# Wider copies into the stacks of a causal attention, its accumulator in the PSUM ring, and part of the scaling on ScalarE

### Which function is being tuned?

```python
# L0: full attention, 32-wide queries and keys, gamma*out + x
attn = softmax(einsum('bnm,bmj->bnj', Q, K)); out = einsum('bcj,bij->bci', V, attn); x = gamma*out + x
# L1 and L3: group norm (32 groups), then full attention over 256 channels, output projection, + x
scores = einsum('bci,bcj->bij', q, k) * c**-0.5; attn = softmax(scores); x = x + conv1x1(attn . v, wo, bo)
# L2: layer norm, causal attention with 8 heads of 32 that share one key and one value head, feed-forward
x_ln = ln(xs); q = (x_ln @ wq) * 32**-0.5; k, v = split(x_ln @ wkv)
sim = where(causal, -max, q . k); out = softmax(sim) . v @ wo
av = ln(out + xs); ff = gelu(ln(ln(av) @ w1 + b1)) @ w2 + b2; x = ff + av
```

### What does the change do?

The stacks of an image are filled by three groups of 12 copies instead of eight: the first group writes both head groups and 512 queries at once (four stacks), the others both head groups and 256 queries. The maxima and the shift of block k + 1, instead of k + 2, are made during block k, for k of 3 and more, within its first two thirds. The accumulator becomes a unit of the ring, which now has eight banks. In the layers L1 and L3 ScalarE, not VectorE, multiplies the probabilities by the inverted sums. The strings of the order of all five engines are new.

```diff
-RING = 7
+RING = 8
-SCALED_BY = ["dve"] * len(FULL)
+SCALED_BY = ["dve" if l == "L0" else "act" for l, b in FULL]
...
 def fills(k, places):
-    ahead = max_events(k + 2) + [("shift", k + 2)] if k + 2 < K else []
     if k == 0:
-        ahead = [("xn", 1)] + ahead
+        ahead = [("xn", 1)] + max_events(2) + [("shift", 2)]
     elif k == 1:
-        ahead = [("q2", 1)] + ahead[:2] + [("kv", 1)] + ahead[2:] + [("vt", 1)]
-    out = evenly(ahead, 0, places) if ahead else []
+        ahead = [("q2", 1)] + max_events(3) + [("shift", 3), ("kv", 1)]
+    elif k == 2:
+        ahead = [("vt", 1)]
+    else:
+        ahead = max_events(k + 1) + [("shift", k + 1)] if k + 1 < K else []
+    out = evenly(ahead, 0, places if k < 3 else 2 * places // 3) if ahead else []
...
-        qs = shared("qs", [P, STACKS, 4, QUARTER], r_s, F32R)
+        qs = shared("qs", [P, HG, 4, 2 * QUARTER], r_s, F32R)
...
-        ring = ctx.enter_context(nc.psum_tensor("ring", [P, RING + 1, HALF], F32))
-        acc = ring[:, RING, :]
+        ring = ctx.enter_context(nc.psum_tensor("ring", [P, RING, HALF], F32))
...
-            def stacks(b, k):
-                hg, qi = BLOCKS[k]
-                wait_read(sp, f"C{b}.q2{qi // 2}")
-                if k >= STACKS:
-                    wait_filled(sp, causal_name(b, last_exp[k - STACKS]))
-                for g, src in enumerate((q2[0], q2[0], q2[1])):
-                    for a in range(4):
-                        sp.dma_start(qs[DH * g:DH * (g + 1), k % STACKS, a, :].bitcast(F32),
-                                     src[DH * a:DH * (a + 1), hg, token_quarter(qi)].bitcast(F32)
-                                     ).then_inc(stack_in[k % STACKS], 16)
-                    yield
+            def stacks(b, q0, n):
+                wait_read(sp, f"C{b}.q2{q0 // 2}")
+                if q0:
+                    wait_filled(sp, causal_name(b, last_exp[HG * (q0 - 1) - 1]))
+                elif b:
+                    wait_filled(sp, causal_name(b - 1, last_exp[K - 1]))
+                at = (q0 % 2) * QUARTER
+                for a in range(4):
+                    for g, src in enumerate((q2[0], q2[0], q2[1])):
+                        sp.dma_start(qs[DH * g:DH * (g + 1), :, a, at:at + n].bitcast(F32),
+                                     src[DH * a:DH * (a + 1), :, q0 * QUARTER:q0 * QUARTER + n].bitcast(F32)
+                                     ).then_inc(stack_in[q0 // 2 + q0 % 2], 16)
+                    if a % 2:
+                        yield
...
             def causal_chain():
                 for b in range(B):
-                    for k in range(STACKS):
-                        yield from stacks(b, k)
-                    yield from shifts(b, 0)
-                    yield from shifts(b, 1)
-                    for k in range(2, K):
+                    yield from stacks(b, 0, HALF)
+                    for k in range(K):
                         yield from shifts(b, k)
-                        if k + 2 >= STACKS and k + 2 < K:
-                            yield from stacks(b, k + 2)
+                        if k == 3 or k == 5:
+                            yield from stacks(b, k // 2 + 1, QUARTER)
...
             def causal_values(b, e):
                 if jt == 0:
-                    if b or k:
-                        wait_read(pe, f"C{b}.o{k - 1}" if k else f"C{b - 1}.o{K - 1}")
+                    open_unit(name)
                     wait_read(pe, f"C{b}.vt{BLOCKS[k][1] // 2}")
+                acc = slot(name)[:, 0, :]
```

More of the change, by code:

```diff
@@ L36 @@
         ("L3", 2), ("L3", 3)]
-SCALED_BY = ["dve"] * len(FULL)
+SCALED_BY = ["dve" if l == "L0" else "act" for l, b in FULL]
 ORDER = {
     "PE": (
[L45 to L56, removed]
-    "ACT": (
[L58 to L63, removed]
-    "DVE": (
[L65 to L72, removed]
@@ new lines @@
+        "0F2eF60F2Fe50F2h5F02F46FFF0F24Fg02FFF3F50h2FFF30FFF75F135F0F2460F24F60F24FFF5F02F47FFF0Fc460FFF17FFFdf0F2F0e"
+        "h2F0F4g2F04F62Faaef0h4FfFcgacFf6Fac02Ffeegaegbe61cCdeFFahcCegaCF2F4haacCh4a4caCFgFFfc0ghabC7ecCegFFbdCeFbdag"
+        "bhgCCd5CbChc4F61g3F1Ff3Cbf5dC1fd0fhFc3f0dfFC3h5hFa3C7aCFfFdCFag3FafCa5a2ehFa46acCFeaFFfeC2CFaC50cC4fFCgFFaC2"
+        "eCa6FcFdhCFaChf3F0FC5dCh0CF5F3CCh0gF24FCh02F46FFF0Fh24Fg07FgcFF3FCaf057FcFF0eg7FaFF7acbe6afF2aec6a6fcaF4Fdag"
+        "ce0fchf25hCab3F5habCdhbC2F5eac0fCF2e5FFaFcaC4gcaF6dcd0cCFe62eCaFheFgCFae6caF4b1g3eFFF17FFF1hCCfChC3cfFbfCbf5"
@@ new lines @@
+        "dC5ac4gFab2gFe6eC24acg3CFaC52egFC46FcaecC40gbFdfFgbFd6CFac20egCF2C4gFCFaCFdC6eF02gC4aFCcFfFga1CdC6FhFFaCcC6F"
+        "0eCFC2Ce6aF1F35FCh13F50Fhc35FFghF0F2Ceg4F02FgFF3F0fc5h4FFF0cfhd0bFhFFfcae7gcageca6Fe2acf6a2FfCga4F2hgaCehaC4"
+        "20gecFeCg2e0eFcCe6ca3fFhg02hCdFaCFdfFahC2eaFge0f2aFh57FFF2F057FFF20FFF5hCCbCdC5hacFaCcaaCcaaehc5a4cC0FgfcCeC"
+        "0fcCegcFeCcge0cgdfCdf53hfCCaCdCh5CFh0dC5dFCa3c0fhFC3fC7aFdCFfCFbC3CFCh5c0F3Ch5FFF0Fc36f0FFbcF3Cg5FFFac46afF2"
+        "0f6F2F0efhc4g4h2F0egegcd0fF2hegae2Ffahf07cCdfFFabcCegaCF1adFddChdddCdaf35hchbCF3a2aCFFfdaFeCf3afhafF50ccCCdC"
@@ new lines @@
+        "cC5gaFFdaCFcaaCcgaegcaaC27eabCaCFdbCdfaFcCFeacheacCeagfCCcCaCgCaeCcCagehCcChaCeChCCChaCbhahgC02F460F2F4602F4"
+        "6F02F46FFF0F24F60FFF1F357FFF07FFF"),
+    "ACT": (
+        "FFFFCFFFFFCCFFCCFFCCFFFFCFFFFFCFFFFFFFFFFFFFFFFFFFFFFFFFFFFCFFFFFFFCCFFFCCFFFFFFFCFCFCCCCCFFCCFFCCCCCCCCCFFF"
+        "CCCCCFCCCCCCCCCCCFFCFFFFFFFCFCFFCCFFFCCFFCFFFCFCCCCFFFCFFCFCCCCFFFFCCCFFFCCCCCCCFFFCCFFFCCFFCFFFFCFFFCFCCCFF"
+        "FCFCCFFCCFFCCFCFCCFFCFCFFCCFCCFCCCCFFFCFFFFCFCCCCFFCFCFFFCCCCFFFCFCFFFCCCCFCFCFCCFCFFFFFCFCCFFFCFFFCCCFFFCCC"
+        "FFCFCFFFCCCFFFCFCCCCCFFFCCCFCFFCCFFCFFFCFFFFCCCFCFFFCCCFFFFCCCCCCCFCFFFCFCCFCCFFFCCCCFFFCFCFFCFFCCCFFFCFCCCC"
+        "CFFCCFFFFFFFFFFFCCCCFCCCCFCFCFCCCCCCFCFFCCFFCFCCCCFCFFCCCFFCCFFCFFCCCCCFFFFCFFCFFFFCFCCCCFFCCFFFFFFFFCFCFCCF"
+        "FCFCCFFCFCFFCCFCCCCCCCCCCCFFCFCCFFFCCCCCCFCFCCFFCCCCCCFCCCCCCCCCCCCCCCCCCCCCCCCCCCCCCCFFFFFFFFFFFFFFFFFFFFFF"
+        "FFFFFFFFFF"),
@@ new lines @@
+    "DVE": (
+        "CFFFFCFFFFFFCCFFCCFFCCFCFFFFFCFFFFFCFFFFFFFFFFFFFFFFFFFFFFFFFFFFFCCFCFFFFCCFCCFCCFFFCFFFFCFCCCFFCCCCCFFFFFCC"
+        "CCCFCCCCCCCCFFFCCCCCCCCCFCCCCCFFCCCCCCCCCCCFCCCCFFCFCFCFFFCFCCFFFCCCCFCFCCCCCFCCFCCCFCFFCCFCFCCFCCFCCFCCFCCC"
+        "FCFFCCCFCCCCCCCCFFFCCFCFFFFFCCCCFFFCCCCFCCCFCFFCFFCCFCFFCFFFCCCFCCCCCFFCCCFFFFFCCCCFFFFCCCCCFFFCCCCCFFCFCCCC"
+        "CCCFFCCCCCCCCFFCCFFCCCCFCCCFCCFCCFCCCFCCCFCFCFFFFFFFFCCCCCCCCFCCCCCCCFCCCFFCCCFFCCCFFCFFFCCCFCCCCCFCCFCFCFFF"
+        "CFCCFCCCCCCFCCCCFFFCFFFCCCCFFFCCCCFCCCFCFCFFCCFCCFFFCCCFFCCCFCCFFFCCFCFFCCCCFFFCCCCCFFFFCFCFCCCFCFFCCCCFCCCF"
+        "CCFCCCCCFCCCCFCCCFFCCCFCCCCCFCCCFCCCCFFFFFFFFFFFFFFCCCCCCCCCCCCCCFCCCCCCCFCCCCCFCCCCCFCCCCCFFCFCCFCCCFCCCFCF"
+        "CCFCCCFFCCCCFFFCCCCCCCFCFCFCCCCFCCCCFFFCCFCCFFFCCFCFFFCCCCFFFCCCCFCFFCCFCCCFCCCCCCCCFCCCCFCCCCCCCCCCFCCCCCCF"
+        "CFCCCCFCCCCFFCCCCCCCCCCCCCCCCCCCCCFCCCCCCCFCCCCCCCCCCCCCCCCCCCCCCCCCCCCCCCCCCCCCCCCCFFFFFFFFFFFFFFFFFFFFFFFF"
@@ L73 @@
         "FFFF"),
     "POOL": (
-        "FCCCCCCCCCCCCCFCCCCCCCCCCCCCCCCCCCFCCCCCCCCCCCFCCCCCCCCCCCCCCCCCCCFCCCCCCCCCCCFCCCCCCCCCCCCCCCCCCCFCCCCCCCCC"
+        "FCCCCCCCCCCCCCCFCCCCCCCCCCCCCCCCCCFCCCCCCCCCCCFCCCCCCCCCCCCCCCCCCCCCFCCCCCCCCCFCCCCCCCCCCCCCCCCCCFCCCCCCCCCC"
         "CCCCCCCCCCCCCCCCCCCF"),
     "SP": (
-        "FCCCCCCCCCCCCCCCCCCCCCCCCCCCCCCCCFCCCCCCCCCCCCCCCCCCCCCCCCCCFCCCCFCCCCCCCCCCCCCCCCCCCCCCCCCCCCCCCCFFCCCCCCCC"
-        "CCCCCCCCCCCCCCCCCCCCCCCCCCFFFF"),
+        "FCCCCCCCCCCCCCCFCCCCCCCCCFCCCFCCCCCCCCCCCCCCFFCCCCCCCCCCCFCCCCFCFF"),
@@ L80 @@
 }
+FULL_BANKS, CAUSAL_BANKS = "01234567", "abcdefgh"
 BLOCKS = [(hg, qi) for qi in range(NQ) for hg in range(HG)]
@@ L219, in causal_units @@
                 if is_final(e):
-                    out.append((causal_name(b, e), "act", 0))
+                    out.append((causal_name(b, e), "act", 1))
             elif e[0] not in NO_UNIT:
@@ L228, in queries, with causal_openings @@
     return QUARTER - max(jt * P - BLOCKS[k][1] * QUARTER, 0)
+def causal_openings():
+    width = {u[0]: u[2] for u in causal_units()}
+    out = [u for u in width if u[0] == "p"]
+    for b in range(B):
+        for e in causal_schedule():
+            if e[0] not in NO_UNIT and (e[0] != "values" or e[2] == 0):
+                out.append(causal_name(b, e))
+    return [(name, width[name]) for name in out]
 def ring_places(order):
-    full, causal = ([u for u in units if u[2]] for units in (full_units(), causal_units()))
-    queues = {"0123456": iter(full), "abcdefg": iter(causal)}
+    queues = {FULL_BANKS: iter([(u[0], u[2]) for u in full_units()]), CAUSAL_BANKS: iter(causal_openings())}
     place, previous = {}, {}
@@ L240, in ring_places @@
                 at = banks.index(ch)
-                name, _, width = next(units)
+                name, width = next(units)
                 place[name] = at
@@ L251, in weave @@
     for ch in order:
-        next(full if ch in "F0123456" else causal)
```

(39 more changed lines are left out.)

### Where does the old version spend its time?

How to read it: one execution, slowest core, us unless ns; L and a number is a source line. 1 busy time by engine, 2 the same in 40 slices (tenths; PEclk the granted TensorE clock), 3 DMA queues, 4 the chain that set the end, 5 groups by cost and what they waited for, 6 DMA issues and landing times.

```text
span 1556.6 us, 22518 instructions
## 1 busy us (share of the span) xinstructions
PE 1359.5 (87%) x9152; PEld 1084.6 (70%) x9152; DVE 871.3 (56%) x1854; ACT 589.2 (38%) x877; POOL 92.3 (6%) x134
## 2 busy tenths in 40 slices
PE   6889948999998779999999849998899779899698
PEld 5778736777777657777777737776677656666586
DVE  3534436777456546766546625865655537774542
ACT  3423323353444314244435404342544323445232
POOL 0000000100000000100000000000001000011000
PEclk9889968999999869999999969999999969999799
DMA  5000010000000110000000010000000010000000
GB/s 168 1 0 1 28 42 15 17 12 1 1 1 1 38 31 22 25 25 1 1 1 1 1 41 11 22 25 15 1 1 1 14 28 25 18 14 3 14 1 27
DMA packets 27526, 27.10 MB, mean 17 GB/s; under 512 B 7329, under 2 KB 24225, under 8 KB 27425
## 3 DMA queue, kind: packets, MB, share of 16 engines
q1 hardware_dynamic: 27424, 25.67, 5.6%
HBM read 8.61 MB, written 4.19 MB: 8 GB/s over the span
## 4 chain that ended last, share of the span: by engine, by line
PE 76%; SPq 8%; DVE 8%; ACT 5%; issue 2%; DMA 1%; POOL 0%; DVEq 0%; ACTq 0%
PE ring L657 25%; PE ring L708 22%; PE ring L948 8%; SPq L573 7%; PE ring L930 5%; PE ring L700 5%; PE ring L917 4%; PE ring L857 1%; DVE part_max L1533 1%; ACT probs L1006 1%; PE ring L892 1%; PE ring L736 1%; ACT cprobs L1174 1%; DVE shift_max L1249 1%; PE ring L919 1%
## 5 line engine op out<-in xcount | busy, mean ns | idle before, releaser
L708 PE MATMUL ring<-probsT,vt 128*128 128x256 f32 x1536 | 362.2, 388 | 14.2 <-ACT probsT L1017 13.7
L708 PEld LDWEIGHTS ring<-probsT,vt 128*128 128x128 f32 x1536 | 288.0, 193 | 64.9 <-ACT probsT L1017 17.6
L1174 ACT ACTIVATE cprobs<-ring 128x1024 f32<-128x1024 f32 (+1 forms) x160 | 150.4, 940 | 269.0 <-PE ring L930 268.3
L1006 ACT ACTIVATE probs<-ring,neg_max 128x1024 f32<-128x1024 f32 x96 | 107.0, 1115 | 203.7 <-DVE neg_max L1250 92.8
L917 PE MATMUL ring<-ks,qs 96*128 96x512 f32 (+3 forms) x384 | 139.6, 442 | 46.3 <-issue 23.8
L1533 DVE TENSOR_REDUCE part_max<-ring 128x2 f32<-128x1024 f32 (+2 forms) x112 | 127.4, 1141 | 48.8 <-PE ring L919 28.7
L930 PE MATMUL ring<-qs,ks 98*128 98x256 f32 (+1 forms) x640 | 115.9, 305 | 43.3 <-DMA qs<-max_rows 37.1
L930 PEld LDWEIGHTS ring<-qs,ks 98*128 98x128 f32 x640 | 93.5, 197 | 65.4 <-DMA qs<-max_rows 38.5
L917 PEld LDWEIGHTS ring<-ks,qs 96*128 96x128 f32 x384 | 82.2, 224 | 64.2 <-issue 47.6
L1249 DVE TENSOR_REDUCE shift_max<-ring 128x1 f32<-128x1024 f32 x64 | 78.3, 1223 | 64.5 <-PE ring L657 61.8
L700 PE MATMUL ring<-consts,probs 128*128 128x128 f32 x768 | 103.4, 280 | 11.3 <-ACT probs L1006 4.2
(11 more groups left out here) (215 smaller groups left out, 2237.7 us busy)
## 6 DMA issues: line engine op xcount, KB each, us to landing
qs<-q_hi SPq DMA_DIRECT2D x256, 32.0 KB, 1.8
x<-x_dram SPq DMA_DIRECT2D x4, 1024.0 KB, 6.1
qs<-q_lo SPq DMA_DIRECT2D x128, 32.0 KB, 1.8
out_dram<-z SPq DMA_DIRECT2D x6, 512.0 KB, 2.8
qs<-max_rows SPq DMA_DIRECT2D x128, 2.0 KB
out_dram<-x SPq DMA_DIRECT2D x2, 512.0 KB, 2.8
raw_L_wv<-L_wv_dram SPq DMA_DIRECT2D x2, 256.0 KB, 5.9
raw_L_woT<-L_woT_dram SPq DMA_DIRECT2D x2, 256.0 KB, 6.2
```

The lines of the kernel that those rows point to most:

```text
L708: last = mm(o[:, ct * QUARTER:(ct + 1) * QUARTER], vt[:, j, ct * P:(ct + 1) * P], probsT[:, qi % (NQ - 1), j, :], start=j == 0, stop=j == ...
L1006: A(probs[:, ti % 2, :], flat(full_name(l, b, ("s", ti))), ACT.Exp, bias=neg_max[:, ti:ti + 1], accum_out=row_sum[:, ti:ti + 1]).then_inc( ...
L1174: A(causal_probs(step, n), heads(name)[:, :, 0:n], ACT.Exp).then_inc(read_done["c", "act"], 1)
```

### How long did it take before?

| what | value |
| --- | --- |
| median of 3 runs | 1556.02 us (1555.89 to 1557.31) |
| profiled execution, its own time | 1558.38 us |
| profiled execution, span | 1556.6 us |
| mean granted TensorE clock | 0.928 |
| TensorE busy | 1359.5 us (87%), 9152 matmuls |
| VectorE busy | 871.3 us (56%) |
| ScalarE busy | 589.2 us (38%) |
| L1261, VectorE scales the probabilities | 96 times, mean 760 ns |
| L1006, ScalarE exponentials of the full chain | 96 times, mean 1115 ns |
| L573, stack copies | 384 of 32 KB |
| L581, shift copies | 128 of 2 KB |
| first of 40 slices, moved by DMA | 168 GB/s |

### What happened to the run time?

Change in run time: -3.2%.

The kernel after the change takes 1506.1 us (median of 4 runs, 1499.48 to 1512.05) against 1555.95 us; the ratio is 0.968, with a 95% interval of 0.963 to 0.973. The forecast was 1496 us in 1462 to 1532 us. The profiled execution took 1499.48 us, over a span of 1497.7 us.

A forecast was written before the change was run, and what follows sets the result against it. The prediction took TensorE to bound the kernel, busy 87% of the span. Per image it counted 11 us of idle time and 4 us of clock, 15 x 4 = 60 us, all else 0: 1556 - 60 = 1496 us, between 1462 and 1532.

The forecast's parts named there:

- What bounds: Whole kernel: TensorE bounds, busy 87% of the span, and most of the rest lies where one image's causal attention opens.
- The first shift lands 15 to 20 us sooner: Opening of each image's causal attention: with 12 stack copies for 48, the first shift lands 15 to 20 us sooner.
- the shift's place behind 48 copies: Sync queue, first image: first shift copy issued only at 225.23 us, behind 48 copies of about 0.63 us each.
- the 10 to 12 us that were counted for moving 1.5 MB: Stack copies in the opening: 1.5 MB at 168 GB/s is 9 us, so 10 to 12 us until stacks are complete.
- 11 us of idle time for each image: Opening of each image: 11 us of TensorE idle time removed, out of the first shift's 15 to 20 us.
- 4 us of clock for each image: Opening of each image: 4 us gained from TensorE's clock not falling or rising sooner.
- Nothing for the scaling, the ring and the accumulator: Scalings moved from VectorE to ScalarE, accumulator in the ring, eighth bank: each counted as 0, as neither engine bounds.
- The size: Whole kernel: 15 us in each of four images, 60 us in all, from 1556 to 1496 us.
- The rival: one block ahead costs waits: Maxima and shifts one block ahead: 24 later blocks each wait 3.6 us, 86 us back, 1582 us; chance of slower 0.09.

### Why was the prediction right, and which of its terms were off?

The main cause of the gain is the opening of each image's causal attention: 12 wide copies in place of 48 narrow ones that the sync queue issued one after the other at about 0.63 us each, while TensorE had little else to do (19.1 us of work in the first 40 us, against 34.0 us after the change). With the first four stacks of each image wide in the old kernel, and only the layout, the semaphores and the sync queue's order fitted to that, the time was 1502.4 us, against 1555.2 us without it and 1506.1 us for the whole change. With narrow copies put back into the changed kernel it was 1562.7 us.

- **What bounds.** That TensorE bounds, and that its openings are where time could be had, held. Its waits at the products that read the stacks were 72.1 us before and 3.1 us after.
- **The first shift lands 15 to 20 us sooner.** This was too much. Measured from the first stack copy to the first shifted product, it was 34.8 us in the old kernel, 23.6 us in the changed one (184.66 to 208.3 us) and 21.5 us with the four wide stacks alone in the old order: 11.2 and 13.3 us sooner. The forecast put the whole delay down to the shift's place behind 48 copies. In the old kernel the rows to be shifted were only ready 21.6 us after the first stack copy, as the second block's stack and its max products came first, and the place in the queue cost the last 9.6 us before the shift copy. With the four wide stacks alone the rows were ready after 17.8 us and were copied at once. Moving the first two shifts ahead of the third and fourth stack, with the copies as narrow and as many as before, gave only 1548.2 us. The stacks themselves took 10.0 us (187.70 to 197.66 us), inside the 10 to 12 us that were counted for moving 1.5 MB.
- **11 us of idle time for each image.** The whole change took 43.4 us off TensorE's idle time, 10.9 us an image. With the four wide stacks alone it was 43.1 us. In the whole change that figure is a net one: 69.0 us went from the waits at the stacks, and about 26 us came back as other waits of the new order. The forecast had neither of these two, so that their difference meets its 11 us is in part luck.
- **4 us of clock for each image.** Busy time fell by 15.5 us over four images in the profiled runs, 3.9 us an image, with the same 9152 matmuls. The granted clock in the first opening had stood at 0.52 and 0.55 and stands at 0.82 and more after; over the 130 us from the first stack copy of each image the granted clock was 0.84 to 0.88 before and 0.95 to 0.99 after. Not all of the 15.5 us is the openings', though: with the four wide stacks alone the first stack copy came 6.35 us earlier than in the old kernel, with the same order of work ahead of it, at a clock of 0.90 and 1.00 from 50 to 100 and 100 to 150 us against 0.86 and 0.93. No part of that change acts before the first stack copy, and two more kernels with the old order ahead of it had that copy at 191.13 and 187.8 us. So this part is most likely the chance of one profiled run. In the profile of the changed kernel with the later stacks narrow again, a run of 1510.65 us at a mean clock of 0.945, the busy time was only 7.5 us below the old kernel's, 1.9 us an image. The Trainium skill says in "TensorE: Matmul & The Clock Gate", section "Part 1: The HAM clock gate", that the throttled state is the default and activity releases it; the trace agrees: in the old kernel 0.50 was granted from 230 to 240 us, behind 10 us with only 1.17 us of work, and 1.00 from 180 to 190 us, where the engine was busy throughout.
- **Nothing for the scaling, the ring and the accumulator.** With the scaling back on VectorE the changed kernel took 1499.2 us (1496.5 to 1500.8), not to be told from 1506.1 us (1499.5 to 1512.1). The ring and the new order weren't tried apart from each other; all that the change does beside the copies leaves the kernel, with narrow copies, at 1562.7 us against 1554.7 us before, so together they bring nothing by themselves.
- **The size.** The forecast was 60 us and the medians moved by 50 us. The profiled runs moved by 58.9 us, 43.4 us of it idle time and 15.5 us busy time; in the slower run just named, with the later stacks narrow, the idle time was 40.2 us below the old kernel's, so of the two terms it is the clock's that varies more from run to run. The four runs of the changed kernel fall into two pairs, 1499.5 and 1501.7 us at a mean clock of 0.953 and 0.954, and 1510.5 and 1512.1 us at 0.943 and 0.942; the profile is of the first pair. Why a run gets the one clock or the other wasn't found.
- **The rival: one block ahead costs waits.** The forecast feared that making the maxima one block ahead instead of two would cost up to 86 us, 3.6 us for each of 24 blocks. The count was wrong: only blocks 4 to 7 are made one block ahead, which is 16 in four images and would be 58 us, or 1554 us in all. It cost hardly any wait for shift rows: 1.4 us over all blocks. Of the 26 us that came back elsewhere, 6.4 us stand where TensorE transposes the maxima and waits for them (1.4 us before, 7.8 us after); whether the shorter lead or another part of the new order makes that wait isn't shown. What the forecast did not see is that the wide later copies need the shorter lead. All copies wide, in the old order, took 1597.7 us, 43 us more than before: the later pairs of stacks, which can only be loaded once block 1 (or 3) has read the old ones, were wanted at once, and the max products waited 78 us for them in eight waits of up to 11.2 us. The new order asks for them one block later, and none of its waits is for a later stack.

### What carries over to other kernels?

When one engine waits behind a queue of small copies, first ask what the queue's issuing costs: here 48 copies of 32 KB took 30 us of issue in each of four places, and moving the same bytes with 12 copies gave the whole gain of 3.2%. Reordering the queue moved most of the wait to the next consumer and gained 6.5 us. A wider copy also fills and frees more buffer at once, so check that the consumer's order leaves its whole duration between the last read of the old contents and the first use of the new, or keep the narrow form there, which cost nothing here.

### What did the runs show of the hardware?

- A copy on the sync queue took 0.59 us to issue whether it moved 32 KB or 128 KB (0.60 us), and started about 0.63 us after the one before it. The 128 KB ones landed a median of 2.3 us after issue, the 32 KB ones 1.8 us, so the rate in a stretch of 10 us within the copies went from 48 and 52 GB/s in the old kernel to 139 GB/s in it with the four wide stacks alone. The Trainium skill says in "DMA: Bandwidth & Descriptors", section "Issuing engines are not separate DMA queues", that the sequencer time to start a DMA is usually small relative to the DMA itself. Here it was 0.59 us of the 1.8 us that one 32 KB copy took to land, and with 48 in a row the landings overlapped and the starts added up to 30 us; the measurement decides.
- A wait that the profile calls "issue" can be a wait for a copy: the 23.8 us of it at the max products fell to 0.6 us with the wide copies, came back as 17.5 us with narrow ones in the new order, and grew to 79.8 us with all copies wide in the old order. There, one such wait of 10.03 us ended at 257.82 us, about 2 us after the last of the group's 12 copies had started at 255.69 us. Where such a wait stands at a product that reads copied data, look at when the last copy of its group started.
